# A two-layer graph kernel: sorted edges scattered in rows of 16 words, two units of 256 slots to a group

**Profiler page.** One profiled execution on the slowest core, in us unless ns is written; L12 is line 12 of the kernel. 1 busy time (PEld: TensorE's weight loads), 2 busy tenths in 40 slices (PEclk: granted clock), 3 DMA queues, 4 the chain that ended last, 5 costly groups with the idle time before them and its releaser, 6 DMA issues. The chain is left out here.

```text
span 5796.2 us, 108642 instructions
## 1 busy us (share of the span) xinstructions
PE 4587.7 (79%) x25285; PEld 3905.6 (67%) x25286; DVE 4018.2 (69%) x11566; ACT 2225.4 (38%) x8407; POOL 4144.5 (72%) x4084
## 2 busy tenths in 40 slices
PE   5888865777777777777777448889999898888897
PEld 2777764656666666666656338788888787777786
DVE  8998956666666666666676666666666666666664
ACT  4988850000000000000000265555555555555553
POOL 0788876777777777777777347777777777777773
PEclk7988866676666666666676557876877778787876
DMA  1000003333333333333334522222222222222236
GB/s 43 15 18 18 18 5 94 101 102 102 102 102 102 102 102 102 102 101 101 102 102 98 50 51 54 54 54 53 53 53 53 53 54 53 54 53 54 54 51 49
DMA packets 192408, 388.50 MB, mean 67 GB/s; under 512 B 78489, under 2 KB 102563, under 8 KB 192167
## 3 DMA queue, kind: packets, MB, share of 16 engines
q0 software_dynamic: 159168, 361.59, 27.1%
q1 hardware_dynamic: 31162, 20.67, 1.3%
q10 hardware_dynamic: 1836, 4.03, 0.3%
HBM read 367.60 MB, written 15.20 MB: 66 GB/s over the span
## 5 line engine op out<-in xcount | busy, mean ns | idle before, releaser
L837 POOL DMA_INDIRECT h_rows<-h_table,idx_ring x1824 | 1749.4, 959 | 726.7 <-issue 532.3
L837 POOL DMA_INDIRECT kv_rows<-kv_table,idx_ring x1824 | 1799.6, 987 | 556.6 <-issue 555.1
L975 PE MATMUL psum<-q_sb,hotT 128*128 x3648 | 786.7, 384 | 424.8 <-DVE prod L1012 424.0
L975 PEld LDWEIGHTS psum<-q_sb,hotT 128*128 128x128 f32 x3648 | 681.0, 279 | 533.8 <-issue 533.1
L989 PE MATMUL psum<-vx,hot 128*128 128x136 f32 x3648 | 850.9, 403 | 148.7 <-DVE acc L1043 147.1
L954 ACT ACTIVATE vx<-clip 128x32 f32<-128x32 f32 x456 | 104.5, 229 | 2240.2 <-DVE clip L1036 2240.2
L989 PEld LDWEIGHTS psum<-vx,hot 128*128 128x128 f32 x3648 | 734.2, 290 | 312.5 <-issue 238.4
L393 POOL DMA_INDIRECT sorted_edges<-stage,addr x414 | 584.8, 1413 | 274.1 <-ACT stage L543 148.3
L1012 DVE TENSOR_TENSOR prod<-psum,kv_rows 128x512 f32<-128x512 f32 x456 | 315.3, 691 | 628.3 <-DMA kv_rows<-kv_table,idx_ring 627.4
L1405 DVE SCALAR_TENSOR_TENSOR prod<-psum,h_rows 128x128 f32<-128x128 f32 x1824 | 529.5, 346 | 237.8 <-DMA h_rows<-h_table,idx_ring 221.1
L1363 PE MATMUL psum<-h_rows,hotw 128*128 128x129 f32 x3648 | 666.6, 339 | 0.0
(11 more groups left out here) (204 smaller groups left out, 6038.4 us busy)
## 6 DMA issues: line engine op xcount, KB each, us to landing
kv_rows<-kv_table,idx_ring POOLq DMA_INDIRECT x1824
h_rows<-h_table,idx_ring POOLq DMA_INDIRECT x1824
sorted_edges<-stage,addr POOLq DMA_INDIRECT x414, 2.3
kv_table<-kv SPq DMA_DIRECT2D x21, 256.0 KB, 2.1
rows<-loc_rows SPq DMA_DIRECT2D x228, 4.0 KB
out<-q_sb SPq DMA_DIRECT2D x2, 1536.0 KB
h_sb<-h_now SPq DMA_DIRECT2D x21, 128.0 KB, 2.0
h_table<-acc SPq DMA_DIRECT2D x1, 1820.0 KB, 11.0
```

The lines of the kernel that those rows point to most:

```text
L837: pool.indirect_dma_start(out=G[:, u, j, :], out_offset=None, in_=table, in_offset=bass.IndirectOffsetOnAxis(ap=idx[:, u, j:j + 1], axis=0 ...
L975: last = nc.tensor.matmul(Q_ps[k][:, j * P:(j + 1) * P], hotT[:, k, j * P:(j + 1) * P], q_sb[:, ds(blk, 1), :].rearrange("p o f -> p (o f) ...
```

**Timings so far.**

| what | us |
|---|---|
| time, median of 3 (5784.35 to 5794.7) | 5791.94 |
| the profiled execution, its time | 5797.91 |
| the profiled execution, its span | 5796.2 |
| PE busy | 4587.7 (79%) |
| POOL busy | 4144.5 (72%) |
| DVE busy | 4018.2 (69%) |
| ACT busy | 2225.4 (38%) |
| the sort's scatters, POOL, 414 of 1413 ns | 584.8 |
| layer 0's gathers, POOL, 1824 of 987 ns | 1799.6 |
| layer 1's gathers, POOL, 1824 of 959 ns | 1749.4 |

**Task.**

```python
h = jnp.maximum(_layernorm(x, axis=-1), 0.0)
# layer 0, 8 heads: src are the rows, dst the columns
qE = (h[src] @ Wq).reshape(evar, 8, 16)
kE = (h[dst] @ Wk).reshape(evar, 8, 16)
vE = (h[dst] @ Wv).reshape(evar, 8, 16)
expAtt = jnp.exp(jnp.clip(jnp.einsum('ehd,ehd->eh', qE, kE), -10.0, 10.0))
att = expAtt / (segment_sum(expAtt, src)[src] + 1e-08)
res = segment_sum((att[..., None] * vE).reshape(evar, 128), src) + h
x = x + layernorm(res) * gamma + beta
# layer 1
h = jnp.maximum(_layernorm(x, axis=-1), 0.0)
alpha = beta1 * sum(h[src] * h[dst]) / (norm[src] * norm[dst])
alpha = jnp.exp(alpha - segment_max(alpha, src)[src])
x = x + segment_sum(alpha / segment_sum(alpha, src)[src] * h[dst], src)
```

**Modification.** A row of the sort holds 16 words instead of 4, and can begin at any word of the table, so that a chunk's words of a block follow directly on those of the chunk before; the rest of a last row is overwritten by the next chunk, and a chunk's scatters wait for those of the chunk before to land. There are 6 scatters a chunk instead of 23, of 64 bytes a partition instead of 16; the chunk's matrix is 96 columns wide instead of 92. The table is filled beforehand with words that name no source and spread destinations. Blocks begin at units of 256 slots, and a group of 512 slots is two units, that can belong to two blocks: 429 groups instead of 456. The table comes back at the start of layer 0 with the slots across, and TensorE turns it. In both layers each group has two block numbers on TensorE and VectorE and two sums to add; in layer 1 also two maxima.

```diff
-ROW = GT
+ROW = 16
 CG = (P * CHUNK + NBUK * (ROW - 1) + ROW * P - 1) // (ROW * P)
-ALL_ROWS = (E + NCHUNK * NBLK * (ROW - 1)) // ROW
-GROUPS = (ALL_ROWS + NBLK * (P - 1)) // P
-ROOM = GROUPS + NCHUNK * CG
+UPG = 2
+UW = GE // UPG
+UNITS = (E + NBLK * (ROW - 1 + UW - 1)) // UW
+GROUPS = -(-UNITS // UPG)
+UNITS = UPG * GROUPS
+TPU = GT // UPG
 NT = GT * GROUPS
...
                            allow_small_or_imprecise_dtypes=True).then_inc(s_const, 1)
-            with pool.Fori(0, NCHUNK // 2) as t:
+
+            def scatters(t, r):
+
+
+                pool.wait_ge(s_addr, 2 * t + r + 1)
+                pool.wait_ge(s_stage, 2 * t + r + 1)
+                need(pool, s_scat[1 - r], 16 * CG * (t + r))
+                pool.sem_inc(s_go, 1)
+                for g in range(CG):
+                    pool.indirect_dma_start(
+                        out=words_of, out_offset=bass.IndirectOffsetOnAxis(ap=addr[:, r, g:g + 1], axis=0),
+                        in_=stage[:, r, g * ROW:(g + 1) * ROW], in_offset=None).then_inc(s_scat[r], 16)
+            for r in range(2):
+                scatters(0, r)
+            with pool.Fori(1, NCHUNK // 2) as t:
                 for r in range(2):
-                    pool.wait_ge(s_addr, 2 * t + r + 1)
-                    pool.wait_ge(s_stage, 2 * t + r + 1)
-                    pool.sem_inc(s_go, 1)
-                    for g in range(CG):
-                        pool.indirect_dma_start(
-                            out=dram["sorted"], out_offset=bass.IndirectOffsetOnAxis(ap=addr[:, r, g:g + 1], axis=0),
-                            in_=stage[:, r, g * ROW:(g + 1) * ROW], in_offset=None).then_inc(s_scat[r], 16)
+                    scatters(t, r)
             for r in range(2):
                 pool.wait_ge(s_scat[r], 16 * CG * (NCHUNK // 2))
-            pool.sem_inc(s_sorted, 1)
...
 
-            link(ts(bk[:, 3:4], bk[:, 2:3], float(P), None, ALU.mult))
-            link(stt(delta[:, :], before[:, :], bk[:, 3:4], first[:, :], ALU.add, ALU.subtract))
+            link(ts(bk[:, 3:4], bk[:, 2:3], float(UW), None, ALU.mult))
+            link(stt(delta[:, :], first[:, :], -float(ROW), before[:, :], ALU.mult, ALU.add))
+            link(ts(delta[:, :], delta[:, :], bk[:, 3:4], None, ALU.add))
...
                 dve.wait_ge(s_rowsread, ch + 1)
-                stt(row_i[:, 0, :], row_f[:, :], 0.5, rho[:, :], ALU.mult, ALU.add).then_inc(s_rowi, 1)
-                dve.wait_ge(s_rowi, 3 * ch + 1)
-                ts(row_i[:, 1, :], row_i[:, 0, :], P - 1, None, ALU.bitwise_and).then_inc(s_rowi, 1)
-                ts(row_i[:, 2, :], row_i[:, 0, :], 7, None, lsr).then_inc(s_rowi, 1)
-                dve.wait_ge(s_rowi, 3 * ch + 3)
                 need(dve, s_scat[r], 16 * CG * t)
-                stt(addr[:, r, :], row_i[:, 1, :], float(ROOM), row_i[:, 2, :],
-                    ALU.mult, ALU.add).then_inc(s_addr, 1)
+                stt(addr[:, r, :], row_f[:, :], 0.5, rho[:, :], ALU.mult, ALU.add).then_inc(s_addr, 1)
 
...
             dve.wait_ge(s_gidread, 1)
-            dve.wait_ge(s_back, 16)
-            link(nc.vector.tensor_scalar(loc_f[:, :].bitcast(i32), slots[:, :], PACK - 1, None, ALU.bitwise_and))
-            link(nc.vector.tensor_scalar(loc_f[:, :], loc_f[:, :].bitcast(i32), -1.0, None, ALU.add))
-            link(nc.vector.tensor_scalar(slots[:, :], slots[:, :], PACK.bit_length() - 1, None,
-                                         ALU.logical_shift_right))
             dve.wait_ge(s_q, 2 * (NCHUNK - 4))
...
+            for n, (a, b) in enumerate(LOADS):
+                pe.wait_ge(s_words[n], 32 if b == SLABS else 16)
+                for k in range(a, b):
+                    w = min(P, NT - k * P)
+                    last = nc.tensor.transpose(word_ps[:, k, 0:w], words[0:w, k, :], ident[0:w, 0:w])
+                last.then_inc(s_across, 1)
+            pe.wait_ge(s_decoded, len(LOADS))
...
                     k = (u + 3) % NEAR
-                    blk = block_of(pe, blkid, i + 3)
...
-                        last = nc.tensor.matmul(S_ps[(u - 3) % 2], hot[:, k, j * P:(j + 1) * P],
-                                                vx[:, k, j, :], start=(j == 0), stop=(j == GT - 1))
+                        last = nc.tensor.matmul(S_ps[(u - 3) % 2][:, j // TPU, :], hot[:, k, j * P:(j + 1) * P],
+                                                vx[:, k, j, :], start=(j % TPU == 0), stop=(j % TPU == TPU - 1))
...
 
         @block.vector
         def _(dve):
             nc.vector.tensor_copy(pick_row[:, :, :], over(ident[0:FOUR, 0:FOUR], P)).then_inc(s_pick, 1)
+            link = Chain(dve, s_v)
+            flat_ps = word_ps.rearrange("p k e -> p (k e)")
+            for n, (a, b) in enumerate(LOADS):
+                a, b = a * P, min(b * P, NT)
+                dve.wait_ge(s_across, n + 1)
+                link(nc.vector.tensor_copy(slots[:, a:b], flat_ps[:, a:b]))
+                link(nc.vector.tensor_scalar(loc_f[:, a:b].bitcast(i32), slots[:, a:b], PACK - 1, None, ALU.bitwise_and))
+                link(nc.vector.tensor_scalar(loc_f[:, a:b], loc_f[:, a:b].bitcast(i32), -1.0, None, ALU.add))
+                nc.vector.tensor_scalar(slots[:, a:b], slots[:, a:b], PACK.bit_length() - 1, None,
+                                        ALU.logical_shift_right).then_inc(s_decoded, 1)
             nc.vector.memset(acc[:, :], 0.0).then_inc(s_zero, 1)
             dve.wait_ge(s_zero, 1)
             dve.wait_ge(s_part, 1)
+
+            def add_unit(g, u, h):
+                blk = block_of(dve, blkid, g, h)
+                if h == 0:
+                    dve.wait_ge(s_sum, g + 1)
+                need(dve, s_acc, UPG * g + h)
+                sums = acc[:, ds(blk * AW0, AW0)]
+                nc.vector.tensor_tensor(sums, sums, S_ps[u % 2][:, h, :], ALU.add).then_inc(s_acc, 1)
 
             def step(i, u, t):
...
                                          prod[:, :].rearrange("p (a d) -> p a d", d=HD), AX_X).then_inc(s_red, 1)
+                if inside(i - 4):
...
                 if inside(i - 4):
-                    blk = block_of(dve, blkid, i - 4)
-                    dve.wait_ge(s_sum, i - 3)
-                    need(dve, s_acc, i - 4)
-                    sums = acc[:, ds(blk * AW0, AW0)]
-                    nc.vector.tensor_tensor(sums, sums, S_ps[u % 2], ALU.add).then_inc(s_acc, 1)
+                    add_unit(i - 4, u, 1)
...
 
+            def add_unit(g, u, h):
+                blk = block_of(dve, blkid, g, h)
+                if h == 0:
+                    dve.wait_ge(s_sum, g + 1)
+                    dve.wait_ge(s_corr, g + 1)
+                need(dve, s_acc, UPG * g + h)
+                sums = acc[:, ds(blk * AW1, AW1)]
+                nc.vector.scalar_tensor_tensor(sums, sums, corr[:, (u - 10) % RING1, h:h + 1], S_ps[u % 2][:, h, :],
+                                               ALU.mult, ALU.add).then_inc(s_acc, 1)
+
+            def cosines(u, a, b):
+                for j in range(a, b):
+                    last = nc.vector.scalar_tensor_tensor(prod[:, j * P:(j + 1) * P],
+                                                          Q_ps[u % 2][:, j * P:(j + 1) * P],
+                                                          G[:, u, j, D + 1:TW], G[:, u, j, 0:D], ALU.mult,
+                                                          ALU.mult, accum_out=cosb[:, u % SOON, j:j + 1])
+                return last
+
             def step(i, u, t):
                 if inside(i - 4):
-                    blk = block_of(dve, blkid, i - 4)
-                    w = (u - 4) % RING1
-                    v = (u - 4) % SOON
-                    old, new = top[:, ds(blk, 1)], newtop[:, w:w + 1]
+                    g, w, v = i - 4, (u - 4) % RING1, (u - 4) % SOON
+                    blks = [block_of(dve, blkid, g, h) for h in range(UPG)]
+                    olds = [top[:, ds(blk, 1)] for blk in blks]
+                    news = [newtop[:, w, h:h + 1] for h in range(UPG)]
+
+                def raised(h):
+                    dve.wait_ge(s_gmax, g + 1)
+                    need(dve, s_top, UPG * g + h)
+                    nc.vector.tensor_tensor(news[h], olds[h], gmax[:, h:h + 1], ALU.max).then_inc(s_newtop, 1)
+
+                def fallen(h):
+                    dve.wait_ge(s_newtop, UPG * g + h + 1)
+                    if h == 0:
+                        need(dve, s_corr, g + 1 - SOON)
+                    nc.vector.tensor_tensor(fall[:, v, h:h + 1], olds[h], news[h], ALU.subtract).then_inc(s_fall, 1)
+
+                def kept(h):
+                    dve.wait_ge(s_fall, UPG * g + h + 1)
+                    nc.vector.tensor_tensor(olds[h], olds[h], news[h], ALU.max).then_inc(s_top, 1)
+
                 if inside(i - 10):
-                    n = (u - 10) % RING1
-                    blk10 = block_of(dve, blkid, i - 10)
-                    dve.wait_ge(s_sum, i - 9)
-                    dve.wait_ge(s_corr, i - 9)
```

(93 more changed lines are left out.)

89 lines of the change are left out of this document (48 added, 41 removed).

**Outcome.** The kernel now needs 5.0% more time.

The changed kernel takes 6084.4 us (median of 8 runs, 6082.05 to 6086.62), the kernel before beside it 5794.35 us: ratio 1.0497, 95% interval 1.0482 to 1.0511. It is about 290 us slower.

A forecast was written before the change was run, and what follows sets the result against it. Sort, layer 0 (paced by GpSimd's gathers) and layer 1 (VectorE setting the pace after the change) were priced separately: 5792 - 95 - 139 + 64 = about 5620 us, 8 times in 10 between 5490 and 5760 us.

The forecast's parts named there:

- 64 us: Layer 1: 429 groups at 5.56 us, VectorE setting the pace, take 2385 us against 2321 us, 64 us more.
- The sort: Sort: VectorE's wait for landed scatters goes and 17 fewer scatters after the last chunk save 29 us; about 95 us less.
- TensorE's turn of the words: Sort: turning the words on TensorE was to cost a few microseconds.
- Layer 0: Layer 0: GpSimd's gathers set 5.16 us a group, the second sum fits VectorE's idle time; 27 groups fewer save 139 us.
- Layer 1, the room: Layer 1: VectorE's waits for rows (60.1 us) and sums (95.6 us) leave 0.79 us a group free.
- Layer 1, the added work: Layer 1: 0.82 us of operations plus one 0.44 us register load in the open overrun VectorE's room by 0.47 us a group.
- The rival named beforehand: Layer 1: VectorE's waits cannot be filled; 6.35 us a group adds about 400 us, ending near 5960 us; slower overall 0.10.

**Why the prediction was wrong.**

The forecast was 5620 us, faster by 170; the kernel takes 6084.4 us, 4.97% slower. **The main cause is VectorE's own time for a group in layer 1.** Finding a second block costs it two more register loads a group, and the second sum and running maximum bring four more operations, three of which wait for one another just before the loads. The pace of the layer went from 5.10 to 6.57 us a group, 492 us over the layer. The forecast had 64 us there, and this difference of 428 us is nearly all of the miss. Four layouts on the chip show the cause, each by layer 1's time from first to last gather:

| VectorE, layer 1 | one block number a group | a number for each unit |
|---|---|---|
| one unit's operations | 5.11 us a group (453 groups of one unit of 512 slots) | 5.39 us |
| two units' operations | 5.82 us | 6.57 us |

The second number alone costs 0.28 us a group, the second unit's operations alone 0.71 us, and both together 1.46 us, more than the sum: VectorE's 0.36 us of waiting for rows a group could be filled only once, and with both changes all that is added beyond it lengthens the step.

Point by point:

- **The sort.** About 95 us were forecast, by the wait for landed scatters and by 17 fewer scatters after the last chunk; 104.3 us came, the first wait is gone and the second shorter, as forecast (which of them gave how much was not measured apart). The few microseconds that the forecast allowed for TensorE's turn of the words do not show: from the start of the last scatter to the first gather it was 895.1 - 876.3 = 18.8 us before and 790.8 - 772.1 = 18.7 after. With the new sort and units of 512 slots the kernel takes 5622.84 us against 5823.29, ratio 0.9657. That this is close to the forecast of 5620 us is chance: it is another kernel, measured against another run of the kernel before.
- **Between the layers.** 27.4 us were not forecast. In the kernel before, rows still arrived after the last gather of layer 0 was issued at 3249.4 us: the transfer engines were 0.83 busy up to 3280 us and VectorE waited 3 to 4 us a group for rows. The padding's gathers there all named row 0; the new filling spreads them. The version with units of 512 slots, which keeps the new filling, has the short stretch too (120.9 us). That it is the repeated row, and not something else of the new table, was argued and not isolated.
- **Layer 0.** 27 groups fewer were to give 139 us and the second sum was to fit into VectorE's 1.3 us of waiting. It fits, but 70.5 us came, since the pace went from 5.16 to 5.32 us: GpSimd's gather takes 1028 ns instead of 988, and with one unit a group it is 991 again. In 1500 to 1660 us, 27 of 125 gathers took over 1.0 us before, each beside VectorE's reduction for all of 0.68 us; after, 60 of 120 did, each beside one of the two sums for all of its 0.29 us. The forecast priced GpSimd as untouched by what VectorE does. Which property of these operations lengthens a gather was not tested.
- **Layer 1, the room.** The forecast counted 0.79 us a group of VectorE's time as free, its waits for rows (60.1 us in 3800 to 4800 us) and for TensorE's sums (95.6 us). The first was free: VectorE's idle time before the products that need the rows, 71.3/196.5 = 0.36 us a group, went to nothing. The second was mostly VectorE's own loads: the sum mostly started right behind the last load, whichever engine the view names, and only about 36 of the 95.6 us lie later than that. So the room was about (71.3 + 36)/196.5 = 0.55 us, an estimate. Another way gives the same: the lower quartile of VectorE's steps before is 4.25 us (the time between its maxima, 3800 to 4800 us), and one step in 12, at the loop's turn, takes about 8, so its own pace is near 4.25 + 3.8/12 = 4.57 us and the room 5.10 - 4.57 = 0.5 us.
- **Layer 1, the added work.** The step "0.82 us of operations and one register load of 0.44 us in the open" failed in its second half. The 0.44 us were half of the issue time before the sum (173.2 us over 197 groups). But a load with its address arithmetic holds VectorE's queue for 0.6 to 0.7 us, and that issue time was only what the 0.74 us comparison beside the first load left over. After the change three loads stood in the open: in one step near 4006 us VectorE sat idle for 2.21 us before the sum, where it was 0.85 us before. Using one block number for both units, two loads fewer, gave back 322.9 us; leaving out the second unit's operations gave back 507.1 us, 1.18 us a group and not 0.82, because a load hides again behind the 0.74 us comparison when no chain ends the step.
- **The account of layer 1.** In 3800 to 4800 us a group went from 5.09 to 6.69 us, by 1.60. VectorE's busy time rose from 660.8/196.5 = 3.36 to 606.1/149.5 = 4.05 us and small gaps by 0.10, together 0.79 us, as forecast (0.82). Its idle time before the sum rose by 1.17 us, where one load of 0.44 was forecast. The wait for rows paid 0.36 us of it, where 0.79 was forecast.
- **The rival named beforehand**, that VectorE's waits cannot be filled, so that layer 1 takes 6.35 us a group and the kernel ends near 5960 us, had the right side and half the reason. The waits for rows were filled to the last. The time before the sum could not be filled, but not because other engines were delayed: it was VectorE's loads, and there were more of them.
- **TensorE's clock** fell along, from 0.77 to 0.69 granted in 3800 to 4800 us, while TensorE's wait for VectorE's maximum rose from 87.8 to 190.9 us. It is not what lost the time: with two loads fewer the layer ran 0.75 us a group faster at the same 0.69, and with the comparison behind the chain 0.19 us faster at 0.66. The windows of 3800 to 4800 us, before and after, in the columns window, length, busy PE, PEld, DVE, ACT, POOL, clock, DMA share, GB/s:

```profile
3800.00:4800.00 1000.00, 911.18 (x5691) 820.42 (x5691) 660.76 (x3140) 583.54 (x2356) 751.78 (x786) 0.77 0.24 53
```

```profile
3800.00:4800.00 1000.00, 809.48 (x4348) 727.33 (x4349) 606.13 (x2998) 444.03 (x1795) 566.45 (x598) 0.69 0.18 41
```

- **The order of the chain.** Placing the long comparison behind the chain took 0.58 us off the idle time before the sum, and 0.39 us came back, 0.21 of it as a wait inside the chain: 79.9 us of the 492 remained as gain. The order is part of the loss, the amount of work the larger one.

The Trainium skill's page Perfetto Trace Analysis (Sequencer Loop) says that a sequencer pushes an engine's instructions into a queue and carries out control instructions itself. The traces agree: one load ran beside the comparison before, and three stood alone where waiting operations ended the step.

**What to carry to other kernels.**

Before a loop's body gets a second dynamic address, count the register loads on the engine that does it, in the records of its queue and not in its idle rows: an idle row shows only the part of a load that no long operation hid. Price an engine's room by its own fastest step plus the loop's turn, and not by the sum of its waits: a wait that the view puts down to another engine can be the engine's own loads. Where a change joins a gain in one stage with finer units in another, time the gain alone: here the sort by itself, with groups of one block as before, is 3.4% faster than the kernel before; the two units took another 60 us off layer 0, added 503 us to layer 1 (2817.9 against 2314.9), and so turned the gain into a loss.

**What the runs showed of the hardware that I had not expected.**

- A load of a block number to a VectorE register records 297 to 320 ns, but successive loads with their address arithmetic and assertion start 0.6 us apart in the kernel before and about 0.7 us apart, with one register operation more each, in the kernel after (one step of each near 4006 us).
- The releaser that a view names for a wait need not be what ended it: in layer 1 of the changed kernel all 81 sums of 3800 to 4800 us put down to ScalarE's correction (175.8 us) start within 0.34 us of the end of VectorE's own last load.
- The turn of the unrolled loop holds VectorE longer than an ordinary step: 5.21 us before the sum there, against 2.21 us in a usual step near 4006 us. For 2.7 us of it, behind the branch, VectorE's queue has no record. The Trainium skill's page Runtime: NRT & Kernel Launch (Instruction fetch mechanics) says that a taken branch to a target outside the fetched pages waits for a transfer of instructions; the gap behind the branch agrees with that, and no run here shows what fills it.
- GpSimd's indirect gathers in layer 0 take 0.95 us or, beside some VectorE operations, mostly 1.1 to 1.2 us: 22% of them were over 1.0 us before and 50% after, in the same 160 us.
